# A sort inside the first graph layer: a row's edge as the innermost index of its one-hots and payloads, and the loop over node columns written out

## The chip, the cores and the metric

The kernel runs on one core of one Trainium2 chip. The metric is the device time of one execution in microseconds (us).

## The reference

Four graph layers run one after another on x (3125 nodes, 128 channels) over the same 103125 edges; each one's output is added to its input and layer-normed. `src` and `dst` are the edges' ends, sorted by `dst`. Cut to what matters here:

```
L0: ef  = relu(edge_attr @ We1 + be1) @ We2 + be2;  ef *= sigmoid(ts @ Wt + bt)
    msg = relu([x[src], ef] @ Wn1 + bn1) @ Wn2 + bn2
    out = segment_sum(msg, dst) + x
L1: attn = q[src] . k[dst] / 4 + silu(len @ We1 + be1) @ We2 + be2;  attn *= cut(len)
    softmax over the edges of one src, out = segment_sum(attn * v[dst], src), @ Wo + bo, layer norm
L2: x @ w_self + mean over neighbours of x[src] @ w_neigh
L3: mish of a normed graph convolution
```

The second layer sums over `src`, but the edges come sorted by `dst`. So the kernel sorts them into cells, each of them one window of 64 `dst` nodes and one of 25 columns of `src` nodes, with 128 slots, while the first layer runs.

## The kernel before

Sizes: P = 125 partitions of edges, K = 15 edges of a partition in a step, in G = 5 groups of GK = 3; S = 55 steps; NB = 25 columns of nodes; NW = 49 windows; KR = EDGE_ROW = 18 edges in a row; FIELDS = 5 values carried per edge; SLOTS = 128.

**`rows_of_windows`** runs once, before the first layer. For each window it gathers 128 rows of 18 edges, one row to a partition, and a chain of VectorE operations (L1487 to L1503) writes the five fields of each edge into `pay`, whose index order is (window, edge, field). Each waits for the one before, and nothing else runs.

**`fast_l0`** is the first layer. Its work is written by hand in slots: step s has five, and a stage with a lag works a few groups ahead. TensorE turns the edge features (L1687), multiplies them (L1699, L1705), spreads the times (L1693), multiplies by the edge half of Wn1 (L1712) and adds the messages up by node (L1722). GpSimd issues three indirect gathers per group (`xa_got`, L1956) and one scatter per step (L1965). VectorE adds the gathered node rows (L1888), ScalarE applies relu (L1800). Every engine runs its own in-order program, with semaphores between. The steps that the hand-written ends don't cover are in a hardware loop (`eng.Fori`), one step to an iteration.

One window of the sort rides on each of steps 1 to 49. On VectorE: in slot 0 `member`, a one-hot of an edge's node column (L1897), and its running count `upto` (L1901); in slot 1 `carried`, `member` times the payload (L1908); in slot 3 the rank is picked out into `place` (L1914, L1917); in slot 4 `at_slot`, the one-hot of the place among 128 slots (L1922). TensorE, at the top of the next step, ahead of all its other work (`fill`, L1748), multiplies 18 pairs, one for each edge k of a row:

```
for k in range(KR):
    ins_ = pe.matmul(slots_ps, at_slot[:, k, :], carried[:, k, :, :].rearrange("p c b -> p (c b)"), ...)
```

with `at_slot[:, k, :]` (128 values side by side) as the stationary operand and `carried[:, k]` (125 values side by side) as the moving one.

**`attend_by_cells`** is the attention of the second layer. A body per node column j runs over 13 groups of cells, with the late half of the work of j - 1 and j - 2 in it. `iterations` writes out j = 0 to 3, then a hardware loop of 10 iterations with two j in each, then the last ones:

```
for j in range(4):
    body(j, j % 2, j // 2)
with eng.Fori(0, (NB - 5) // 2) as m:
    body(m * 2 + 4, 0, m + 2)
    body(m * 2 + 5, 1, m + 2)
for j in range(NB - 1, NB + 2):
    body(j, j % 2, j // 2)
```

Of the kernel before, what the change touches and what calls it, by code (L numbers as in the profile page):

```python
# [8 lines left out]
BF16 = mybir.dt.bfloat16  # L9
F16 = mybir.dt.float16  # L10
I32 = mybir.dt.int32
ALU = mybir.AluOpType
# [14 lines left out]
SLOTS = 128  # L27
EDGE_ROW = 18
FIELDS = 5
# [10 lines left out]
def bcast(ap, n):  # L40

    return ap.unsqueeze(2).to_broadcast([ap.shape[0], ap.shape[1], n])


def rows(ap, a):

    return ap.unsqueeze(1).to_broadcast([ap.shape[0], a, ap.shape[1]])
# [1345 lines left out]
def rows_of_windows(g, lay):  # L1393
# [7 lines left out]
    KR = EDGE_ROW  # L1401
# [5 lines left out]
    gathered = g.rows_gathered  # L1407
    sbl = lambda name, shape, dt=F32: lay.enter_context(g.sbuf(name, shape, dt))
    t["slot_len"] = sbl("slot_len", [SLOTS, 3, NB, NW], BF16)
    t["pay"] = pay = sbl("pay", [SLOTS, NW, KR, FIELDS], BF16)  # L1410
    t["group"] = group = sbl("group", [SLOTS, NW, KR], BF16)
    with ExitStack() as ph:
        sb = lambda name, shape, dt=F32: ph.enter_context(g.sbuf(name, shape, dt))
# [49 lines left out]
        def _(dve):  # L1463
# [19 lines left out]

            dve.wait_ge(gathered, 16 * NW)
            src, dst, length = (got[:, :, i * KR:(i + 1) * KR] for i in range(3))
            field = lambda c: pay[:, :, :, c:c + 1].rearrange("p v k o -> p v (k o)")
            link(dve.tensor_scalar(quot[:], src, 1.0 / NB, None, ALU.mult))  # L1487
            link(dve.tensor_copy(ints[:], quot[:]))
            link(dve.tensor_copy(quot[:], ints[:]))
# [84 lines left out]
def slots(eng, S, slot, ahead, first=2, stop=None):  # L1574

    stop = S - 1 if stop is None else stop
    for n in range(-ahead, 0):
        slot(-1, n + G)
    for s in range(first):
        for i in range(G):  # L1580
            slot(s, i)
    with eng.Fori(first, stop) as s:
        for i in range(G):
            slot(s, i)
    for s in range(stop, S):
        for i in range(G):
            slot(s, i)
# [16 lines left out]
def fast_l0(g):  # L1604
# [6 lines left out]
    KR = EDGE_ROW  # L1611
# [3 lines left out]
    with ExitStack() as ph:  # L1615
# [12 lines left out]
        out_rows = sb("out_rows", [R, W])  # L1628
        begin, member = sb("begin", [SLOTS, NB, KR], BF16), sb("member", [SLOTS, NB, KR], BF16)
        upto, placed = sb("upto", [SLOTS, NB, KR], BF16), sb("placed", [SLOTS, NB, KR])  # L1630
        place, at_slot = sb("place", [SLOTS, KR], BF16), sb("at_slot", [SLOTS, KR, SLOTS], BF16)
        carried = sb("carried", [SLOTS, KR, FIELDS, NB], BF16)
        slots_sb, rows_sb = sb("slots_sb", [SLOTS, FIELDS * NB]), sb("rows_sb", [FIELDS * NB, SLOTS], BF16)
        ea_ps, h1_ps, ts_ps, ef_ps = ps("ea_ps"), ps("h1_ps"), ps("ts_ps"), ps("ef_ps")
        pre_ps, sum_ps, row_ps = ps("pre_ps"), ps("sum_ps"), ps("row_ps")
# [45 lines left out]
        def _(pe):  # L1681
# [61 lines left out]
            def fill(w):  # L1743
                pe.wait_ge(carried_ready, w + 1)
                pe.wait_ge(picked, w + 1)
                pe.wait_ge(at_ready, w + 1)
                for k in range(KR):
                    ins_ = pe.matmul(slots_ps, at_slot[:, k, :], carried[:, k, :, :].rearrange("p c b -> p (c b)"),  # L1748
                                     start=(k == 0), stop=(k == KR - 1))
                ins_.then_inc(slotted, 1)  # L1750

# [102 lines left out]
        def _(dve):  # L1854
# [49 lines left out]
            def carry(w):  # L1904
                dve.wait_ge(member_ready, w + 1)
                wait_count(dve, slotted, w)
                payload = t["pay"][:, bass.ds(w, 1), :, :].rearrange("p o k c -> p (o k) c")
                dve.tensor_tensor(carried[:],  # L1908
                                  member[:].rearrange("p b k -> p k b").unsqueeze(2).to_broadcast([SLOTS, KR, FIELDS, NB]),
                                  payload.unsqueeze(3).to_broadcast([SLOTS, KR, FIELDS, NB]), ALU.mult).then_inc(carried_ready, 1)  # L1910

            def places(w):
                dve.wait_ge(ranked, w + 1)
# [5 lines left out]
            def to_slots(w):  # L1919
                dve.wait_ge(place_ready, w + 1)  # L1920
                wait_count(dve, slotted, w)
                dve.tensor_tensor(at_slot[:], rows(t["count_b"][:], KR), bcast(place[:], SLOTS), ALU.is_equal)\  # L1922
                    .then_inc(at_ready, 1)

            def slot(s, i):
# [17 lines left out]
            dve.memset(begin[:, :, 0:1], 0.0).then_inc(begun, 1)  # L1943
            dve.wait_ge(begun, 2)
            dve.memset(out_rows[:], 0.0)
            slots(dve, S, slot, G, 2, NW + 1)
            nodes_out(S - 1, 0, 0)

# [81 lines left out]
def attend_by_cells(g, q2, kv, total, peaks):  # L2030
# [17 lines left out]
    with ExitStack() as ph:  # L2048
# [33 lines left out]
        TALLIES = -(-NC // PAIR)  # L2082
        block = ph.enter_context(nc.Block())

        def iterations(eng, body):

            for j in range(4):
                body(j, j % 2, j // 2)  # L2090
            with eng.Fori(0, (NB - 5) // 2) as m:
                body(m * 2 + 4, 0, m + 2)
                body(m * 2 + 5, 1, m + 2)
            for j in range(NB - 1, NB + 2):
                body(j, j % 2, j // 2)

        def has(j):
# [13 lines left out]
        def _(sp):  # L2111
# [27 lines left out]
                    load(j + 1, 0)  # L2139
                    load(j + 1, 1)  # L2140

            iterations(sp, body)
            for b in two:
                sp.wait_ge(tally_stored[b], 16 * len(range(b, NB, 2)))

# [1 line left out]
        def _(pe):  # L2147
# [96 lines left out]
                    if slot == 2 and has(j - 1):  # L2244
                        peaks_spread(j - 1, 1 - b)

            iterations(pe, body)

        @block.scalar
        def _(act):  # L2250
# [54 lines left out]
                        if d % PAIR == PAIR - 1 or d == NC - 1:  # L2305
                            tally_done(*late, twos if b and slot >= LATE else twos - 1)

            iterations(act, body)

        @block.vector  # L2310
        def _(dve):
# [111 lines left out]
                    if c == NC - 1:  # L2423
                        score_first(j, b)

            iterations(dve, body)

        @block.gpsimd
        def _(pool):
            def keep_weights(j, b, c):  # L2430
                n = j * NC + c
                m = len(cells(c))
                pool.wait_ge(weight_ready, j + 1)
                wait_count(pool, summed, n - 1)
                pool.sem_inc(pool_tick, 1)
                pool.tensor_copy(msg[(b + c) % 2][:, 0:m, C:W], weight[b][:, cells(c)[0]:cells(c)[-1] + 1, :]).then_inc(weight_kept, 1)  # L2436

            def body(j, b, twos):
                for slot, c, late, later in steps(j, b):
                    if late:  # L2440
                        keep_weights(*late)

            iterations(pool, body)
    g.clear_semaphores()


# [284 lines left out]
```

## Time and profile before

| | |
|---|---|
| median of 3 runs | 4045.19 us (4013.89 to 4082.74) |
| profiled execution | 4042.53 us |
| its span, first to last instruction | 4040.8 us |
| TensorE busy | 3039.3 us, 75% |
| VectorE busy | 2385.5 us, 59% |
| GpSimd busy | 1486.5 us, 37% |
| ScalarE busy | 1405.4 us, 35% |

The span has five stretches: up to 340 us loading, layout and the rows of the windows; 340 to 1940 us the first layer with the sort; 1940 to 2115 us its end and q, k, v; 2115 to 3610 us the attention by cells; then the last two layers. PE is TensorE's matmuls, PEld its weight loads, DVE VectorE, ACT ScalarE, POOL GpSimd, SP SyncE. An engine's busy share says little by itself, since it is an average over these stretches.

### The profile page before, as it was taken

To read this page: it belongs to the slowest core of one execution; us is meant where nothing else is said; L and a number is where in the kernel's file an instruction comes from. 1 tells how busy PE (TensorE), PEld (TensorE's weight loads), DVE (VectorE), ACT (ScalarE), POOL (GpSimd) and SP (SyncE) were. 2 spreads that over 40 slices of the span, in tenths; PEclk is the share of its full clock that TensorE was granted. 3 is DMA by queue.
4 is the path that set the end of the run, shared out by engine and by line. 5 is a ranking of instruction groups with operands and counts; after the bars stand their busy time and mean duration, and the time that the engine had idled before them with its cause. 6 is when DMAs were issued, how large, how long until landed. Compare 5 with 4: busy or idle time off the path is not lost. (4 is left out here: it accounts for less than half of the span.)

```text
span 4040.8 us, 65142 instructions
## 1 busy us (share of the span) xinstructions
PE 3039.3 (75%) x19436; PEld 2182.2 (54%) x19436; DVE 2385.5 (59%) x4680; ACT 1405.4 (35%) x2790; POOL 1486.5 (37%) x1278
## 2 busy tenths in 40 slices
PE   0006989889899998989229999988988888972771
PEld 0003555555555555555128777777877777761441
DVE  3123656656656565563526777677777777866316
ACT  1002433434333343343114444444444444531001
POOL 1045888888888888887100000000000000000000
PEclk9997878887878788787666877787788788886885
DMA  2202222222222222222031121111121121202350
GB/s 51 47 22 77 53 51 55 52 52 54 53 52 54 52 54 52 53 54 56 26 97 67 69 83 57 69 70 70 69 82 58 69 84 57 83 25 87 113 199 17
DMA packets 185484, 256.98 MB, mean 64 GB/s; under 512 B 93833, under 2 KB 148266, under 8 KB 184092
## 3 DMA queue, kind: packets, MB, share of 16 engines
q1 hardware_dynamic: 113292, 196.98, 14.5%
q0 software_dynamic: 71968, 57.04, 6.4%
q8 instruction: 138, 2.26, 0.2%
q14 instruction: 86, 0.70, 0.1%
HBM read 217.35 MB, written 35.66 MB: 63 GB/s over the span
## 5 line engine op out<-in xcount | busy, mean ns | idle before, releaser
L1956 POOL DMA_INDIRECT xa_got<-xa_table,xa_slot x825 | 1238.0, 1501 | 330.5 <-issue 213.1
L2436 POOL COPY msg<-weight 128x32 f32<-128x32 f32 (+1 forms) x325 | 101.9, 314 | 1582.1 <-PE sum_bank L2210 1337.8
L2255 ACT ACTIVATE hid<-len_ps,L_gnn_be 128x512 f32<-128x512 f32 (+1 forms) x325 | 215.3, 663 | 702.0 <-PE len_ps L2152 701.5
L2210 PE MATMUL sum_bank<-msg,to_src_f 128*125 128x136 f32 x2450 | 453.9, 338 | 0.0
L2328 DVE TENSOR_TENSOR prod<-k_ps,q_cell 128x512 f32<-128x512 f32 (+1 forms) x325 | 214.1, 659 | 321.1 <-PE k_ps L2170 290.4
L1882 DVE SCALAR_TENSOR_TENSOR efT<-ef_ps,L_gnn_be,gateT 128x375 f32<-128x375 f32 x275 | 166.5, 605 | 388.6 <-PE ef_ps L1705 387.6
L2210 PEld LDWEIGHTS sum_bank<-msg,to_src_f 128*125 128x125 f32 x2450 | 387.8, 230 | 0.0
L2181 PE MATMUL bias_ps<-L_gnn_We_T,hid 128*128 128x8 f32 x2450 | 383.1, 282 | 0.0
L2181 PEld LDWEIGHTS bias_ps<-L_gnn_We_T,hid 128*128 128x128 f32 x2450 | 373.4, 232 | 6.2 <-issue 6.2
L1712 PE MATMUL pre_ps<-Wn_edge,efT 128*125 128x128 f32 x1650 | 301.8, 327 | 0.8 <-DVE xa_got L1888 0.8
L1699 PE MATMUL h_ps<-eaT,L_gnn_We 64*128 64x375 f32 x550 | 296.7, 625 | 0.7 <-ACT eaT L1784 0.6
L1722 PE MATMUL sum_ps<-msg,onehot 125*64 125x132 f32 x1650 | 291.0, 322 | 0.5 <-ACT msg L1800 0.5
L1705 PE MATMUL ef_ps<-h1T,L_gnn_We 128*128 128x375 f32 x550 | 269.4, 577 | 18.1 <-DVE efT L1882 17.7
L1794 ACT ACTIVATE h1T<-h_ps,L_gnn_be 128x375 f32<-128x375 f32 x275 | 158.9, 578 | 342.4 <-PE h_ps L1699 342.3
L1800 ACT ACTIVATE msg<-xa_got 125x384 f32<-125x384 f32 x275 | 143.8, 523 | 379.1 <-DVE xa_got L1888 378.2
L1712 PEld LDWEIGHTS pre_ps<-Wn_edge,efT 128*125 128x125 f32 x1650 | 242.4, 220 | 58.4 <-issue 54.5
L1888 DVE TENSOR_TENSOR xa_got<-pre_ps,xa_got 125x384 f32<-125x384 f32 x275 | 152.5, 555 | 190.9 <-PE pre_ps L1712 159.3
L2160 PE MATMUL q_ps<-q,from_src 125*128 (+1 forms) x2450 | 243.9, 257 | 0.0
L1722 PEld LDWEIGHTS sum_ps<-msg,onehot 125*64 125x64 f32 x1650 | 211.7, 157 | 40.9 <-issue 16.0
L2160 PEld LDWEIGHTS q_ps<-q,from_src 125*128 125x128 bf16 x2450 | 177.0, 115 | 94.6 <-issue 76.3
L2357 DVE TENSOR_TENSOR msg<-v_ps,weight 128x512 f32<-128x512 f32 (+1 forms) x325 | 211.9, 652 | 23.9 <-PE v_ps L2197 23.0
L1789 ACT ACTIVATE gateT<-ts_ps,L_gnn_bt 128x375 f32<-128x375 f32 x275 | 157.6, 573 | 192.7 <-PE ts_ps L1693 192.5
(357 smaller groups left out, 5078.8 us busy)
## 6 DMA issues: line engine op xcount, KB each, us to landing
counts_in<-counts_dram SPq DMA_DIRECT2D x50, 784.0 KB, 4.9
ea<-in_edge_attr_dram SPq DMA_DIRECT2D x275, 93.8 KB
src_row<-cell_rows SPq DMA_DIRECT2D x25, 896.0 KB, 4.3
dst_row<-cell_rows SPq DMA_DIRECT2D x25, 896.0 KB, 6.0
counts_dram<-tally SPq DMA_DIRECT2D x25, 784.0 KB
src_row<-cell_rows SPq DMA_DIRECT2D x25, 672.0 KB, 4.1
dst_row<-cell_rows SPq DMA_DIRECT2D x25, 672.0 KB, 5.7
xa_got<-xa_table,xa_slot POOLq DMA_INDIRECT x825, 3.3
```

What stands on the lines that cost most here:

```text
L1699: pe.matmul(h1_ps[:, 0:GK * P], t["L0_gnn_We1"][:], flat(eaT, i), start=True, stop=True)\
L1705: pe.matmul(ef_ps[:, 0:GK * P], t["L0_gnn_We2"][:], flat(h1T, i), start=True, stop=True)\
L1712: ins = pe.matmul(pre_ps[0:P, k * C:(k + 1) * C], efT[:, i * GK + k, :], t["Wn1_edge"][:], start=True, stop=True)
L1722: ins = pe.matmul(sum_ps[0:R, 0:C + 4], onehot[:, k, :], msg[:, k, :], start=(k == 0), stop=(k == K - 1))
L1882: dve.scalar_tensor_tensor(out=flat(efT, i), in0=ef_ps[:, 0:GK * P], scalar=t["L0_gnn_be2"][:, 0:1], in1=flat(gateT, i), op0=ALU.add, op1= ...
L1956: pool.indirect_dma_start(out=xa[:, k, :], out_offset=None, in_=g.xa[:, :], in_offset=bass.IndirectOffsetOnAxis(ap=xa_slot[:, k:k + 1], ax ...
L2160: ins_ = pe.matmul(q_ps[:, i * C:(i + 1) * C], from_src[(b + c) % 2][:, i * SLOTS:(i + 1) * SLOTS], q2[:, bass.ds(j, 1), u, :].rearrange(" ...
L2181: ins_ = pe.matmul(bias_ps[b][:, v * H:(v + 1) * H], hid[(b + c) % 2][:, i * SLOTS:(i + 1) * SLOTS], t["L1_gnn_We2_T"][:], start=False, st ...
L2210: ins_ = pe.matmul(sum_ps, to_src_f[r][:, i, :], msg[r][:, i, :], start=(v == 0), stop=(v == NW - 1))
L2255: act.activation(hid[(b + c) % 2][:, 0:wide(c)], len_ps[:, 0:wide(c)], ACT.Silu, bias=t["L1_gnn_be1"][:, 0:1])\
L2328: dve.tensor_tensor(prod[:, 0:wide(c)], k_ps[:, 0:wide(c)], q_sb[(b + c) % 2][:, 0:wide(c)], ALU.mult)\
L2357: dve.tensor_tensor(msg[r][:, 0:m, 0:C].rearrange("p k (h d) -> p k h d", h=H), v_ps[:, 0:m * C].rearrange("p (k h d) -> p k h d", k=m, h= ...
```

## The change

In the first layer the tiles of the sort get the edge index k as their innermost one:

- `pay` from (window, edge, field) to (window, field, edge);
- `carried` from (edge, field, column) to (field, column, edge), so that its product reads `member` in the order in which it lies;
- `at_slot` from (edge, slot) to (slot, edge). Its comparison reads a new tile `slot_of` (slot, edge) that holds the slot's number 18 times over, filled once by a copy at the start of `fast_l0`, and `place` with the edge innermost;
- `fill` now takes `at_slot[:, :, k]` and `carried[:, :, :, k]`: both operands of each of the 18 matmuls are read with a step of 18 elements of bf16 (36 bytes).

In the attention the hardware loop is gone: every engine's program has all 27 bodies one after another, with constants in place of loop registers. Sizes, counts of instructions of each kind and their order stay.

```
-    t["pay"] = pay = sbl("pay", [SLOTS, NW, KR, FIELDS], BF16)
+    t["pay"] = pay = sbl("pay", [SLOTS, NW, FIELDS, KR], BF16)
...
-            field = lambda c: pay[:, :, :, c:c + 1].rearrange("p v k o -> p v (k o)")
+            field = lambda c: pay[:, :, c:c + 1, :].rearrange("p v o k -> p v (o k)")
...
-        place, at_slot = sb("place", [SLOTS, KR], BF16), sb("at_slot", [SLOTS, KR, SLOTS], BF16)
-        carried = sb("carried", [SLOTS, KR, FIELDS, NB], BF16)
+        place, at_slot = sb("place", [SLOTS, KR], BF16), sb("at_slot", [SLOTS, SLOTS, KR], BF16)
+        carried, slot_of = sb("carried", [SLOTS, FIELDS, NB, KR], BF16), sb("slot_of", [SLOTS, SLOTS, KR], BF16)
...
-                    ins_ = pe.matmul(slots_ps, at_slot[:, k, :], carried[:, k, :, :].rearrange("p c b -> p (c b)"),
+                    ins_ = pe.matmul(slots_ps, at_slot[:, :, k], carried[:, :, :, k].rearrange("p c b -> p (c b)"),
...
-                payload = t["pay"][:, bass.ds(w, 1), :, :].rearrange("p o k c -> p (o k) c")
-                dve.tensor_tensor(carried[:],
-                                  member[:].rearrange("p b k -> p k b").unsqueeze(2).to_broadcast([SLOTS, KR, FIELDS, NB]),
-                                  payload.unsqueeze(3).to_broadcast([SLOTS, KR, FIELDS, NB]), ALU.mult).then_inc(carried_ready, 1)
+                payload = t["pay"][:, bass.ds(w, 1), :, :].rearrange("p o c k -> p (o c) k")
+                dve.tensor_tensor(carried[:], member[:].unsqueeze(1).to_broadcast([SLOTS, FIELDS, NB, KR]),
+                                  payload.unsqueeze(2).to_broadcast([SLOTS, FIELDS, NB, KR]), ALU.mult).then_inc(carried_ready, 1)
...
-                dve.tensor_tensor(at_slot[:], rows(t["count_b"][:], KR), bcast(place[:], SLOTS), ALU.is_equal)\
+                dve.tensor_tensor(at_slot[:], slot_of[:], rows(place[:], SLOTS), ALU.is_equal)\
...
+            dve.tensor_copy(slot_of[:], bcast(t["count_b"][:], KR)).then_inc(begun, 1)
+            dve.wait_ge(begun, 3)
...
-        def iterations(eng, body):
-            for j in range(4):
-                body(j, j % 2, j // 2)
-            with eng.Fori(0, (NB - 5) // 2) as m:
-                body(m * 2 + 4, 0, m + 2)
-                body(m * 2 + 5, 1, m + 2)
-            for j in range(NB - 1, NB + 2):
+        def iterations(body):
+            for j in range(NB + 2):
                 body(j, j % 2, j // 2)
```

## Rows read from the trace of the kernel before

**Rows 1.** Windows over all engines: busy us, instructions, granted clock, DMA share, GB/s
```profile
400.00:800.00 400.00, 360.12 (x1679) 214.68 (x1677) 242.39 (x484) 155.15 (x366) 333.54 (x219) 0.81 0.22 52
464.66:488.86 24.20, 21.71 (x126) 13.18 (x124) 18.47 (x38) 11.19 (x27) 20.54 (x13) 1.00 0.24 54
2329.80:3588.30 1258.50, 1130.58 (x9619) 964.24 (x9618) 940.42 (x2077) 589.01 (x1049) 85.57 (x273) 0.80 0.18 68
```

**Rows 2.** By tile: duration in ns min/median/max, first and last start us
```profile
L1908 DVE TENSOR_TENSOR carried<-member,pay x49: 4167/4194/4215, 381.2 to 1800.3; 128x2250 bf16<-128x2250 bf16 x49
L1922 DVE TENSOR_TENSOR at_slot<-count_b,place x49: 2547/2548/2551, 396.9 to 1812.7; 128x2304 bf16<-128x2304 bf16 x49
L1956 POOL DMA_INDIRECT xa_got<-xa_table,xa_slot x825: 1178/1196/5112, 340.5 to 1934.2; - x165
```

**Rows 3.** Groups of instructions, whole run: busy us, mean ns, idle before
```profile
L1956 POOL DMA_INDIRECT xa_got<-xa_table,xa_slot x825 | 1238.0, 1501 | 330.5 <-issue 213.1 <-DMA l_sums<-zeros 70.1 <-DVE xa_slot L1892 46.8
L1965 POOL DMA_INDIRECT l_sums<-out_rows,node_slot x55 | 83.3, 1515 | 21.5 <-issue 16.2 <-ACT out_rows L1816 5.0 <-DVE xa_slot L1892 0.3
L2346 DVE TENSOR_TENSOR to_src<-count_b,slot_ids 128x512 bf16<-128x512 bf16 x300 | 205.5, 685 | 0.0
L2320 DVE TENSOR_SCALAR from_dst<-dst_row,half 128x512 bf16<-128x512 bf16 x300 | 104.2, 347 | 0.0
```

**Rows 4.** Timeline of one step: start us, us, instruction, idle before it
```profile
1005.84 4.19 DVE L1908 TENSOR_TENSOR carried<-member,pay 128x2250 bf16<-128x2250 bf16 x1
1007.22 3.83 POOL L1956 DMA_INDIRECT xa_got<-xa_table,xa_slot  x1 [0.30 <-issue]
1018.23 2.55 DVE L1922 TENSOR_TENSOR at_slot<-count_b,place 128x2304 bf16<-128x2304 bf16 x1
1019.07 2.77 POOL L1956 DMA_INDIRECT xa_got<-xa_table,xa_slot  x1 [0.30 <-issue]
1020.92 1.19 PE L1748 MATMUL cell_ps<-carried,at_slot 128*128 128x125 bf16 x18 [2.49 <-DVE at_slot L1922]
1033.10 4.20 DVE L1908 TENSOR_TENSOR carried<-member,pay 128x2250 bf16<-128x2250 bf16 x1
```

**Rows 5.** Waits, whole run: us in total, times, longest
```profile
PE cell_ps L1748 <- DVE at_slot L1922: 136.6, 49, 5.2
PE len_ps L2152 <- issue: 29.1, 9, 3.7
```

**Rows 6.** A window inside that step, as in rows 1
```profile
1024.00:1028.00 4.00, 4.00 (x14) 2.38 (x13) 1.23 (x4) 0.94 (x3) 3.20 (x3) 0.50 0.22 51
```

**Rows 7.** Timeline: VectorE's chain in `rows_of_windows`
```profile
273.70 0.62 DVE L1489 CAST quot<-ints 128x882 f32<-128x882 int32 x1
274.36 1.08 DVE L1490 SCALAR_TENSOR_TENSOR over<-quot,edges_got 128x882 f32<-128x882 f32 x1
276.12 2.60 DVE L1493 SCALAR_TENSOR_TENSOR pay<-quot,less 128x882 bf16<-128x882 f32 x1
280.98 1.39 DVE L1496 TENSOR_SCALAR pay<-quot 128x882 bf16<-128x882 f32 x1
```

**Rows 8.** TensorE: a contiguous f32 stationary operand, then windows of L2538 alone (PE, PEld, clock)
```profile
303.40 1.17 PEld L379 LDWEIGHTS xa_out_ps<-Wn_node,xa_turned 128*125 128x125 f32 x10
3791.00:3794.00 3.00, 3.00 (x14) 3.00 (x15) 0.50 0.00 0
3794.00:3800.80 6.80, 6.80 (x31) 6.80 (x31) 0.97 0.01 2
```

**Rows 9.** Timeline: the scores of j = 0, 3 and 24, and one return of the loop
```profile
2162.66 0.62 DVE L2366 SCALAR_TENSOR_TENSOR score<-dots,dot_scale,bias_ps 128x392 f32<-128x392 f32 x1
2329.78 0.62 DVE L2366 SCALAR_TENSOR_TENSOR score<-dots,dot_scale,bias_ps 128x392 f32<-128x392 f32 x1
2582.07 0.38 PE L2152 MATMUL len_ps<-len_row,We 9*128 9x512 bf16 x1 [3.16 <-issue]
3588.32 0.62 DVE L2366 SCALAR_TENSOR_TENSOR score<-dots,dot_scale,bias_ps 128x392 f32<-128x392 f32 x1
```

More of the change, by code:

```diff
@@ L2140, in body @@
                     load(j + 1, 1)
-            iterations(sp, body)
+            iterations(body)
             for b in two:
@@ L2245, in body @@
                         peaks_spread(j - 1, 1 - b)
-            iterations(pe, body)
+            iterations(body)
         @block.scalar
@@ L2306, in body @@
                             tally_done(*late, twos if b and slot >= LATE else twos - 1)
-            iterations(act, body)
+            iterations(body)
         @block.vector
@@ L2424, in body @@
                         score_first(j, b)
-            iterations(dve, body)
+            iterations(body)
         @block.gpsimd
@@ L2441, in body @@
                         keep_weights(*late)
-            iterations(pool, body)
+            iterations(body)
     g.clear_semaphores()
```

## The prediction

> **What bounds the kernel now.** I read the windows by stretch first. In the first layer TensorE is busy 360 of 400 us at a mean granted clock of 0.81, VectorE 242, GpSimd 334 [rows 1]. GpSimd's figure is really full: its 219 instructions each have the 0.30 us of issue before them that the timeline shows, and 333.5 + 219 x 0.30 = 399. So two engines are at their limit, and both have to be costed.
>
> The sort's instructions come 49 times, the first `carried` at 381.2, the last at 1800.3 [rows 2]: 1419.1 / 48 = **29.56 us a step**.
>
> *GpSimd.* A gather takes 1.196 us in the median, but up to 5.1 [rows 2]. The timeline shows why: the gather that starts inside `carried` (ends 1010.03) ends at 1011.05, the one inside `at_slot` (ends 1020.78) at 1021.84 [rows 4]. GpSimd is held until the VectorE operation is over, then finishes in 1.0 us. Over the run the excess is 1238.0 - 825 x 1.196 = 251 us [rows 2, 3], 5.1 a window. A held gather loses the rest of the operation; gathers come every 1.196 + 0.30 = 1.496 us, so an operation of length L costs L - 0.75 in the mean, 4.19 and 2.55 together 5.2: these two explain it all. GpSimd's own period: 15 x 1.496 + 1.8 for the scatter [rows 3] + 5.1 = 29.4 us.
>
> *TensorE.* It runs without a gap except at `fill`, which waits for `at_slot` all 49 times, 2.8 us each [rows 5]; it starts 0.14 us after `at_slot` ends [rows 4]. In a step wholly at full clock the period is 24.20 us, 21.71 of it busy [rows 1]. The step from 1005.84 to 1033.10 takes 27.26 [rows 4]: after the wait the granted clock falls to 0.50 [rows 6], its lower level of 1.2 GHz, and that costs 27.26 - 24.20 = 3.06 us. Other steps stay low for longer; the mean is 29.56.
>
> In the attention TensorE is busy 90% and a column takes 1258.5 / 21 = 59.9 us [rows 1, 9]. The loop returns nine times, and each time TensorE stands for about 3.2 us with nothing but "issue" to wait for [rows 5, 9].
>
> **VectorE's two long operations.** `to_src`, 512 elements, takes 685 ns and `at_slot`, 2304, takes 2548 [rows 2, 3]: (2548 - 685) / 1792 = 1.04 ns an element and 0.15 fixed. `carried`, 2250 elements, would be 2.49 by that and takes 4.19, 1.79 ns an element; it alone of these reads `member` in steps of 18 elements. That penalty goes for certain. Whether the rate also doubles the rows don't settle: no two-source operation on bf16 there has every operand in unit steps. Its bounds are 1.04 ns (L1490, f32, two sources, 1.08 us for 882) and 0.52 (L1489, one source, 0.62 for 882) [rows 7]. I take 0.52, as bf16 with unit steps on L2320 takes 347 ns where 512 elements of `to_src`, one of its inputs repeated, take 685 [rows 3]: `carried` **4.19 to 1.32**, `at_slot` **2.55 to 1.35**. The other end is 2.49 and 2.55.
>
> The Trainium skill ("VectorE: DVE Perf Modes", Mode 2x_1P) says that a two-source operation makes two results a cycle if all operands are 16-bit and step by one, which would give the same 1.3 us; no row here shows it.
>
> GpSimd's holds: for L under 1.5 us the mean is L squared / 2.99, 0.6 each. Its period becomes 22.4 + 1.8 + 1.2 = 25.4 us, so it stops binding and TensorE decides.
>
> **TensorE's `fill`.** Now 18 pairs take 1.19 us at full clock [rows 4], 66 ns a pair. After, both operands step by 36 bytes. The nearest row is L2538, whose stationary operand (125 columns, f32) steps by 25 elements: 31 pairs in 6.80 us, 219 ns, and 14 in 3.00, 214 ns, at half the clock [rows 8]. The contiguous load of the same shape takes 117 ns [rows 8]. So a strided column costs TensorE 219 / 125 = 1.75 ns whatever the clock, near VectorE's 1.79. No row has a strided moving operand; I take the same rate, beside the load: 128 x 1.75 = 224 ns a pair, 4.03 us, **+2.84 us a step**. Bounds: from 0 (the load goes on at 94 ns, the moving operand at its rate) to both one after the other, 443 ns, +6.8 us. I take the middle because rows on two engines agree on the rate.
>
> The Trainium skill ("SBUF — State Buffer", Door 1: The DMA port swizzle) speaks of 16-byte lines, of which an access that goes to a new one each time pays; 36 bytes is beyond one, and the two rates above agree. It speaks against this change's last part and for its first.
>
> **The step after.** 21.71 + 2.84 + 1.35 (TensorE waits out `at_slot`, which follows the step's last addition as now) + clock loss. For the loss I take the 3.06 of the shortest low spell, not the longer ones: the wait is halved, but 4 us of slow pairs follow it, and these lose nothing by the clock. Sum 28.96, against 29.56: **0.60 x 48 = 29 us**.
>
> **The other edits.** The writes to `pay`: three at 2.60 us, two at 1.39 [rows 7]; with rows of 18 side by side 1.08 each: 3 x 1.52 + 2 x 0.31 = 5.2, and up to 6.1 if two reach 0.62. They are on the path alone: **5.5 us**. `slot_of`, once, at most 2.5 us, lies before the first gather, which waits for the cleared table: GpSimd stands 70.1 us for it [rows 3]. Nothing. Were that cover gone, 2.5.
>
> **The loop written out.** At the least the waits go: 29.1 us [rows 5]. More goes with them, as the clock is low after each. The 22 score rows between 2329.78 and 3588.32 [rows 9] give 21 columns: the nine that begin with a return last 62.1 us in the mean (61.4 to 65.1), ten without one 57.5 (54.4 to 61.4), and the two at the ends 64.5 and 60.7. The three columns already written out, between 2162.66 and 2329.78, take 55.7 [rows 9], and show no wait on issue. With the nine at 57.5: 4.6 x 9 = 41; with the ends also somewhat shorter **45 us**. Bounds: 29, and (59.9 - 55.7) x 21 = 88. The other engines' returns lie beside TensorE's. The code is longer, but columns 0 to 2 run straight through new code without a gap, so I cost its loading at nothing; if it stood 3 us per column, it would take back all.
>
> **Sum.** 29 + 5.5 + 45 = 80 us from the profiled execution's 4042.5: 3962.5. The median of the runs is 2.7 above that execution: **3965 us**, ratio 0.98.
>
> **Rivals.**
>
> *TensorE doesn't pay for the stride.* The pairs stay near 66 ns. For: the strided row is f32, whose contiguous load takes 117 ns, and a bf16 load of 128 columns takes less, so they may be read in another way. Against: VectorE's 1.79 is on bf16 with just this step. Then 21.71 + 1.35 + a loss of some 3 = 26.1, and GpSimd's 25.4 is next. 29.56 - 26.3 = 3.2 x 48 = 155 us, with the other 50: 3838; with the loop at 88, 3795. The Trainium skill ("TensorE: Matmul & The Clock Gate", Weight-path perf modes) has a fast weight load for 128 columns that aren't f32, in four chunks of 32, "packed or strided"; by that the load would not be the bound, and what it says touches only one of the two operands. No row shows it strided. Chance 0.34.
>
> *The strided fill becomes the bound of the layer.* Load and stream don't overlap, 443 ns a pair: 21.71 + 6.8 + 1.35 + 3.06 = 32.9 us a step, 3.4 x 48 = 161 us lost, less 50: 4155, slower. It decides against the change from the point at which the step is 50 / 48 = 1.0 us over the old, a pair at 305 ns, and by over 2% from 400 ns. For: TensorE has no other slack, every 0.1 us is paid 49 times, and a long weak stretch could also hold the clock low, 5 us a step and not 3. Chance 0.12.
>
> *VectorE doesn't double its rate.* `carried` 2.49, `at_slot` 2.55: GpSimd 24.2 + 1.7 + 1.8 = 27.7, TensorE 21.71 + 2.84 + 2.55 + 3.06 = 30.2, 29 us lost, 50 gained: 4024, no change. Chance 0.08.
>
> My forecast has 0.46.
>
> **Range and chances.** Between any two executions some 1% lies by itself (4014 to 4083), so that about 2% is what a measurement of this kernel can tell. The forecast's own range is 3915 to 4010. To hold 8 in 10 it has to take in most of the first rival and the third: **3815 to 4090**. Faster by over 2% means under 3964: the first rival whole, and not quite half of the forecast's case with a little of the rest: 0.34 + 0.19 = 0.53. Slower by over 2% (over 4126): 0.09. Within: 0.38.
>
> **What would show it.** `carried` at 1.3 us and `at_slot` at 1.35; no gather over 2.6 us, and GpSimd with real gaps in the first layer, waiting for TensorE's chain; L1748's 18 pairs at 4.0 us, its wait at 1.3 us; a step of 29.0; `pay`'s writes at 1.08; no wait on issue at L2152, columns of 57 to 58 us. I am wrong if L1748 stays at 1.2 us (far faster) or goes over 7 (slower), if TensorE's clock in the first layer leaves the 0.8 region in either way, or if TensorE had a return of its own loop hidden under `at_slot`: up to 2.5 us could be there unseen, and would then keep the wait at 2.5 us, 1.1 x 48 = 53 us.

## The result, and the profile after

The changed kernel is **slower**: 4251.6 us median (4244.6 to 4264.1) against 4040.4 (4013.9 to 4082.7) on the same chip, ratio **1.055, 95% interval 1.049 to 1.061**. The prediction was 3965 us, range 3815 to 4090. The profiled execution took 4247.7 us, its span 4245.9.

First by tile, the duration in ns (min/median/max) with the first and the last start; these answer to [rows 2].

```profile
L1908 DVE TENSOR_TENSOR carried<-member,pay x49: 1320/1322/1325, 376.8 to 2059.8; 128x2250 bf16<-128x2250 bf16 x49
L1921 DVE TENSOR_TENSOR at_slot<-slot_of,place x49: 1347/1348/1351, 388.8 to 2076.7; 128x2304 bf16<-128x2304 bf16 x49
L1957 POOL DMA_INDIRECT xa_got<-xa_table,xa_slot x825: 1178/1195/2342, 333.5 to 2184.8; - x165
L1748 PEld LDWEIGHTS cell_ps<-carried,at_slot x882: 139/143/166, 390.2 to 2081.9; 128*128 128x128 bf16 x177
L1748 PE MATMUL cell_ps<-carried,at_slot x882: 397/408/414, 390.3 to 2082.1; 128*128 128x125 bf16 x177
```

All that was said of VectorE and GpSimd is there: 1.32 and 1.35 us, and no gather over 2.34 us. But the step, (2059.8 - 376.8) / 48, is **35.06 us** where 29.56 was before and 28.96 was forecast. 5.50 x 48 = 264 us were lost in the first layer.

The group of gathers (busy us, mean ns, idle before and what ended it) shows that GpSimd, at its limit before [rows 3], now stands idle for VectorE's indices. The wait at `fill` (us in total, times, longest) is half of that in [rows 5].

```profile
L1957 POOL DMA_INDIRECT xa_got<-xa_table,xa_slot x825 | 1047.4, 1270 | 752.0 <-DVE xa_slot L1892 498.2
```

```profile
PE cell_ps L1748 <- DVE at_slot L1921: 63.2, 49, 1.3
```

So TensorE sets the step alone. Its windows (us; busy us and instructions of PE, PEld, DVE, ACT and POOL; granted clock; DMA share; GB/s): most of the layer, then four parts of one step.

```profile
400.00:1800.00 1400.00, 1348.35 (x4948) 769.15 (x4948) 570.15 (x1438) 475.04 (x1076) 845.95 (x643) 0.69 0.19 45
1199.25:1203.50 4.25, 4.25 (x19) 2.51 (x19) 0.20 (x2) 0.00 (x0) 3.62 (x3) 0.85 0.22 33
1203.50:1218.50 15.00, 15.00 (x44) 8.47 (x43) 5.89 (x16) 5.30 (x13) 6.98 (x6) 0.50 0.13 31
1221.00:1232.00 11.00, 10.21 (x56) 6.18 (x55) 6.95 (x16) 5.37 (x12) 7.82 (x8) 1.00 0.27 69
```

The granted clock was 0.82 in the same stretch of before and is 0.69. This step is one of the shorter ones, 1232.50 - 1199.25 = 33.25 us. The 18 pairs run first, and the clock falls while they still run (0.85 in the mean); then 15 us of matmuls run at 0.50, the level of 1.2 GHz, and the end of the step at 1.00, 2.4 GHz. TensorE's timeline shows what that does to one and the same instruction, ahead of the pairs, behind them, and at the step's end:

```profile
1194.06 0.90 PE L1699 MATMUL h_ps<-eaT,L_gnn_We 64*128 64x375 f32 x2
1197.07 0.89 PE L1722 MATMUL sum_ps<-msg,onehot 125*64 125x132 f32 x6
1199.25 4.28 PE L1748 MATMUL cell_ps<-carried,at_slot 128*128 128x125 bf16 x18 [1.29 <-DVE at_slot L1921]
1203.46 1.61 PE L1699 MATMUL h_ps<-eaT,L_gnn_We 64*128 64x375 f32 x2
1209.31 1.58 PE L1722 MATMUL sum_ps<-msg,onehot 125*64 125x132 f32 x6
...
1227.30 0.90 PE L1699 MATMUL h_ps<-eaT,L_gnn_We 64*128 64x375 f32 x2
...
1232.50 4.28 PE L1748 MATMUL cell_ps<-carried,at_slot 128*128 128x125 bf16 x18 [1.29 <-DVE at_slot L1921]
```

The pairs take 4.28 us, 238 ns each (1.19 us for 18 before, [rows 4]). At full clock a step would be 21.71 + (4.28 - 1.19) + 1.29 = 26.1 us. The other **9.0 us are the clock**: a mean of 0.69 between the two levels means that (1 - 0.69) / 0.5 = 62% of 35.06 us, 21.7 us, run at the low one (an estimate).

The rest went as forecast. VectorE's chain ahead of the layer (start us, us) answers to [rows 7]:

```profile
275.92 1.08 DVE L1493 SCALAR_TENSOR_TENSOR pay<-quot,less 128x882 bf16<-128x882 f32 x1
279.25 1.07 DVE L1496 TENSOR_SCALAR pay<-quot 128x882 bf16<-128x882 f32 x1
283.24 0.63 DVE L1500 CAST pay<-edges_got 128x882 bf16<-128x882 f32 x1
```

In the attention the scores of j = 0 to 24 are now, by tile:

```profile
L2359 DVE SCALAR_TENSOR_TENSOR score<-dots,dot_scale,bias_ps x25: 622/623/623, 2417.6 to 3792.5; 128x392 f32<-128x392 f32 x25
```

(3792.5 - 2417.6) / 24 = 57.3 us a column against (3588.32 - 2162.66) / 24 = 59.4 [rows 9]: 51 us saved. Together 264 - 51 - 6 = 207 us; the medians differ by 211.

### The profile page after: what moved, and what is told of

The parts are those of the page before. It is cut to its first block and busy times, and to the rows that moved or that the text cites. A ratio compares the mean times of both kernels' runs of the same rounds, so it can differ in the third digit from the quotient of the medians.

```text
span 4245.9 us, 62398 instructions
## 1 busy us (share of the span) xinstructions
PE 3368.7 (79%) x19436; PEld 2333.2 (55%) x19436; DVE 2192.1 (52%) x4681; ACT 1425.4 (34%) x2790; POOL 1326.0 (31%) x1278
## 5 line engine op out<-in xcount | busy, mean ns | idle before, releaser
L1957 POOL DMA_INDIRECT xa_got<-xa_table,xa_slot x825 | 1047.4, 1270 | 752.0 <-DVE xa_slot L1892 498.2
L2429 POOL COPY msg<-weight 128x32 f32<-128x32 f32 (+1 forms) x325 | 112.3, 346 | 1520.3 <-PE sum_bank L2203 1275.7
L1712 PE MATMUL pre_ps<-Wn_edge,efT 128*125 128x128 f32 x1650 | 348.6, 364 | 0.0
L1699 PE MATMUL h_ps<-eaT,L_gnn_We 64*128 64x375 f32 x550 | 346.4, 721 | 0.7 <-ACT eaT L1784 0.6
L1722 PE MATMUL sum_ps<-msg,onehot 125*64 125x132 f32 x1650 | 327.0, 350 | 0.5 <-ACT msg L1800 0.5
L1712 PEld LDWEIGHTS pre_ps<-Wn_edge,efT 128*125 128x125 f32 x1650 | 283.2, 253 | 67.7 <-issue 51.6
L1705 PE MATMUL ef_ps<-h1T,L_gnn_We 128*128 128x375 f32 x550 | 310.4, 657 | 3.2 <-DVE efT L1882 3.2
L1722 PEld LDWEIGHTS sum_ps<-msg,onehot 125*64 125x64 f32 x1650 | 239.1, 173 | 46.7 <-issue 28.8
L1748 PE MATMUL cell_ps<-carried,at_slot 128*128 128x125 bf16 x882 | 209.7, 408 | 63.2 <-DVE at_slot L1921 63.2
L2153 PE MATMUL q_ps<-q,from_src 125*128 125x128 f16 x2450 | 240.1, 254 | 0.0
```

The source lines that it names most:

```text
L1699: pe.matmul(h1_ps[:, 0:GK * P], t["L0_gnn_We1"][:], flat(eaT, i), start=True, stop=True)\
L1705: pe.matmul(ef_ps[:, 0:GK * P], t["L0_gnn_We2"][:], flat(h1T, i), start=True, stop=True)\
L1712: ins = pe.matmul(pre_ps[0:P, k * C:(k + 1) * C], efT[:, i * GK + k, :], t["Wn1_edge"][:], start=True, stop=True)
L1722: ins = pe.matmul(sum_ps[0:R, 0:C + 4], onehot[:, k, :], msg[:, k, :], start=(k == 0), stop=(k == K - 1))
L1748: ins_ = pe.matmul(slots_ps, at_slot[:, :, k], carried[:, :, :, k].rearrange("p c b -> p (c b)"), start=(k == 0), stop=(k == KR - 1))
L1957: pool.indirect_dma_start(out=xa[:, k, :], out_offset=None, in_=g.xa[:, :], in_offset=bass.IndirectOffsetOnAxis(ap=xa_slot[:, k:k + 1], ax ...
```

## The experiments

At first I held one theory (W in the expectations): the clock is lost by the long weak stretch at the head of a step, the wait and then the slow pairs, so that it hangs on their place. Its rivals put the loss elsewhere: in VectorE's new pace, which leaves TensorE as the bound (R: the clock falls whenever TensorE has no other engine to wait for), or in the strided operands as such, wherever their pairs stand. From e9 on the theory has a narrower form, D in the expectations: the wait and the slow pairs right behind it count together, by how long they last without a break. S there is the rival that the sum of slow pairs counts, T that the strided reads do it and a plain wait doesn't.

Steps are worked out as above, from the first and the last `carried`; clock is the mean granted clock of 400 to 1600 us (1800 for those marked \*). Head of a step: TensorE's wait, then `fill`'s pairs right behind it. In e3 the wait is 1.3 us in some steps and up to 2.3 in others, in e11 1.29 and 0.60 by turns.

| kernel | head of a step, us | step us | clock | median us | ratio, 95% |
|---|---|---|---|---|---|
| before | 2.5 + 1.2 | 29.56 | 0.82\* | 4040.4 | 1 |
| after | 1.3 + 4.3 strided | 35.06 | 0.69\* | 4251.6 | 1.055 (1.049 to 1.061) |
| e1_sort_only | 1.3 + 4.3 strided | 35.08 | 0.69\* | 4301.4 | 1.061 (1.054 to 1.067) |
| e2_loop_only | 2.5 + 1.2 | 29.61 | 0.82\* | 4000.5 | 0.986 (0.980 to 0.993) |
| e3_stationary | 1.3 or more + 1.3 | 28.73 | 0.83\* | 3997.0 | 0.986 (0.980 to 0.993) |
| e4_moving | 2.5 + 4.2 strided | 37.45 | 0.64\* | 4252.6 (4076 to 4426) | none |
| e5_pairs | 1.3 + 1.2 | 24.95 | 0.97 | **3777.9** | **0.932 (0.928 to 0.936)** |
| e6_spread | 0.5 + 0.9, five more of 0.9 | 26.19 | 0.94 | 3823.0 | 0.942 (0.938 to 0.947) |
| e7_late | no wait; 4.3 strided | 29.09 | 0.83 | 4003.4 | 0.988 (0.980 to 0.997) |
| e8_pairs_late | no wait; 1.2 | 25.30 | 0.91 | 3787.8 | 0.936 (0.931 to 0.940) |
| e9_halves | 1.3 + 2.2 strided, 2.2 late | 35.67 | 0.67\* | 4292.8 | 1.062 (1.058 to 1.067) |
| e10_longer_wait | 4.4 + 2.1 contiguous | 37.44 | 0.64\* | 4370.7 | 1.082 (1.078 to 1.086) |
| e11_nine_first | 1.3 or 0.6 + 2.2 strided, three of 0.9 | 35.04 | 0.67 | 4253.0 | 1.054 (1.045 to 1.062) |
| e12_nine_last | 0.5 + 0.9, 0.9, 0.9, then 2.2 | 27.09 | 0.93 | 3863.4 | 0.954 (0.945 to 0.962) |

**The two parts of the change.** `e1_sort_only` keeps the loop of the attention, `e2_loop_only` has the loop written out and nothing else.

```diff
 e1: the change, but iterations(eng, body) with its Fori as in the kernel before
 e2: the kernel before, but
+        def iterations(body):
+            for j in range(NB + 2):
+                body(j, j % 2, j // 2)
```

> The sort's new layout alone, with the loop of the attention as before. Before runs at 4040 us, the full change at 4252. Both theories below put the whole loss here: the step of the first layer at 35.1 us (29.56 before) and the attention at 59.4 us a column, so 4300 us. Theory W (weak stretch): the 4.3 us of strided pairs cost 3.1 us a step themselves and keep TensorE's granted clock at its lower level for 17 to 24 us after each, mean clock near 0.69. Theory R (release): the clock falls like that in every step in which TensorE has no other engine to wait for; the strided pairs cost only their 3.1 us. If instead the written-out loop had moved something into the first layer, the step would be back near 29 us.

> The attention's loop written out alone. If the gain seen there (57.3 against 59.4 us a column) is the loop's own, 3985 to 3995 us and no wait on issue at the first product of a column. If it came from the slots that the first layer stored, no gain: 4040 us. The first layer stays at 29.6 us a step.

The whole loss is the sort's: a step of 35.08 us, 6.1% slower. The loop alone gives 1.4%, 53 us from its run of before, 4053; the interval, 0.980 to 0.993, is clear of no change. Together 248 - 53 = 195 us, and 211 were measured for the whole change: they add up, within the 1% that lies between executions.

**The two operands.** `e3_stationary` has only the new `at_slot`, so TensorE's stationary operand is strided and its moving one is not; `e4_moving` is the other way round.

```diff
 e3: the kernel before, but at_slot [SLOTS, SLOTS, KR], slot_of, and
+                    ins_ = pe.matmul(slots_ps, at_slot[:, :, k], carried[:, k, :, :].rearrange("p c b -> p (c b)"),
 e4: the change, but the old at_slot and the old loop, and
+                    ins_ = pe.matmul(slots_ps, at_slot[:, k, :], carried[:, :, :, k].rearrange("p c b -> p (c b)"),
```

> Only at_slot in the new layout: the stationary operand is strided, the moving one contiguous, VectorE's at_slot at 1.35 us and carried still 4.19. In the changed kernel the strided load takes 143 ns where 99 stood before, the matmul 408 where 220 stood, so the moving operand should be the dear one: here 18 pairs in 1.6 to 2.0 us (by my prediction's rate of 1.75 ns a column it would be 4.0). Theory W: no long weak stretch, clock 0.8 or above, step 27.5 to 29 us, 3940 to 4010 in all. Theory R: GpSimd is held less (3.4 + 0.6 us), its own period is 28.3 us, TensorE waits 1.35 us less, so the clock should fall nearly as in the full change: step over 31 us, 4100 or more.

> Only pay and carried in the new layout: the moving operand is strided, the stationary one contiguous, carried at 1.32 us, at_slot still 2.55. Theory W: 18 pairs in 4.3 us, 239 ns each, the clock as low as in the full change or lower (the wait of 2.5 us is back as well), step 35 to 36 us, 4300 to 4350 in all. Theory R: about the same. If load and stream share the blame, the pairs take about 150 ns and the step is near 31 us.

TensorE's timelines, a full-clock step of e3 and a step of e4:

```profile
1233.22 1.31 PE L1749 MATMUL cell_ps<-carried,at_slot 128*128 128x125 bf16 x18 [1.29 <-DVE at_slot L1923]
```

```profile
1188.01 4.21 PE L1748 MATMUL cell_ps<-carried,at_slot 128*128 128x125 bf16 x18 [2.49 <-DVE at_slot L1921]
```

The moving operand is the dear one, 4.21 / 18 = 234 ns a pair; the strided load makes it 73 ns, 1.31 us for 18 where 1.6 to 2.0 was expected. The four executions of e4 took 4076, 4251, 4254 and 4426 us, so it has no ratio. Its step and clock are those of the slowest, the profiled one. The 350 us between the ends, if all lost in the first layer, are 7.3 us a step, so the fastest, with the very same head, ran at some 30 us a step (an estimate), where 35 to 36 was expected; its mean clock over the whole span was 0.811, that of the slowest 0.725. So e4 shows the price of a pair, and not a fixed price of its head. e3's window, clock 0.83, shows GpSimd as the bound, as `carried` still takes 4.2 us and holds it: 1162.85 us busy with 779 instructions, and 779 x 0.30 of issue, make 1397 of 1400.

```profile
400.00:1800.00 1400.00, 1281.26 (x6022) 759.08 (x6022) 822.11 (x1747) 555.73 (x1312) 1162.85 (x779) 0.83 0.23 54
```

**VectorE's gain without TensorE's stride.** `e5_pairs` keeps the old order of indices, so that TensorE's operands lie side by side again, and doubles each repeated value (`pay2`, `place2`), so that on VectorE every innermost pair of elements steps by one. `e8_pairs_late` has `fill` at the end of slot 0 besides.

```diff
+                dve.tensor_copy(pay2[:], bcast(payload, 2)).then_inc(pay_ready, 1)
...
+                dve.tensor_copy(place2[:], bcast(place[:], 2)).then_inc(paired, 1)
...
-                dve.tensor_tensor(at_slot[:], rows(t["count_b"][:], KR), bcast(place[:], SLOTS), ALU.is_equal)\
+                dve.tensor_tensor(at_slot[:].rearrange("p k (a b) -> p k a b", b=2),
+                                  t["count_b"][:].rearrange("p (a b) -> p a b", b=2).unsqueeze(1).to_broadcast([SLOTS, KR, SLOTS // 2, 2]),
+                                  place2[:].unsqueeze(2).to_broadcast([SLOTS, KR, SLOTS // 2, 2]), ALU.is_equal)\
 and carried likewise, 26 columns for 25, from a member_k that carry makes in its order; the loop written out
```

> The loop written out, and VectorE's two operations at the double rate with TensorE's operands contiguous as in the kernel before: at_slot and carried keep the edge as the outer index, and the factor that repeats along a row is stored as pairs, so that every operand steps by one inside a pair. Computes the same. VectorE: carried 1.3 to 1.4 us (26 columns in place of 25), at_slot 1.35, two small operations more. Pairs of TensorE at 66 ns. This separates the theories: theory W (the strided pairs hold the clock low) gives a clock of 0.8 or above in the first layer and a step of 26 to 27.5 us, 3850 to 3900 us in all. Theory R (the clock falls whenever TensorE is the bound) gives a clock near 0.69, a step of 31 to 32 us, 4070 to 4120.

> The kernel of pairs with its contiguous fill also at the end of slot 0: no wait of TensorE for at_slot and no slow pairs. Theory W: no cause left that brings the clock down in the first layer, TensorE could run a step in 21.7 us, and GpSimd's 25.5 to 26 us bounds it: 3800 to 3850 us. Theory R: the clock falls without any wait, step 28 us or more, 3900 and above.

By tile and by window, e5:

```profile
L1915 DVE TENSOR_TENSOR carried<-member_k,pay x49: 1377/1378/1380, 393.9 to 1591.5; 128x2340 bf16<-128x2340 bf16 x49
L1932 DVE TENSOR_TENSOR at_slot<-count_b,place x49: 1347/1348/1351, 405.1 to 1605.7; 128x2304 bf16<-128x2304 bf16 x49
L1751 PE MATMUL cell_ps<-carried,at_slot x882: 217/220/223, 406.6 to 1608.2; 128*128 128x125 bf16 x177
```

```profile
400.00:1600.00 1200.00, 1090.78 (x5958) 656.68 (x5957) 727.18 (x1874) 534.08 (x1297) 966.50 (x767) 0.97 0.26 62
```

VectorE does the same two operations at the same rate as in the change, TensorE waits the same 1.3 us, and the clock is 0.97 and not 0.69. So VectorE's new pace is not what lowers it. GpSimd is again at its limit (966.5 + 767 x 0.30 = 1197 of 1200 us), at 24.95 us a step, where the prediction had 25.4; so R, in which TensorE has to be the bound, isn't settled by e5 but by e6 below. **This version beats both kernels**, 0.932, and by more than the 3850 to 3900 us expected of it. e8, with no wait of TensorE at `fill` and no slow pair, isn't faster (25.30 us a step), and its clock is 0.91: something lowers it there too, in small measure, that neither theory names. GpSimd bounds e8 as well, 969.24 + 758 x 0.30 = 1197 of 1200 us, so that this costs little.

**The same 18 slow pairs in other places.** `e6_spread` has them in six parts of three through slot 0, `e7_late` in one piece at its end.

```diff
 e6, slot() of TensorE:
                 on(first, s, i, 3, S)
+                part(s, i, 0)
                 on(turn, s, i, 4, S)
+                part(s, i, 1)
 and so on; part(s, i, j) issues fill's pairs 3 * j to 3 * j + 2
 e7:
-                if i == 0:
-                    in_window(fill, s, 2, NW)
                 ...
                 on(add_up, s, i, 0, S)
+                if i == 0:
+                    in_window(fill, s, 2, NW)
```

> The full change, with the 18 strided pairs in six parts of three, one behind each stage of slot 0, in place of all at its top. The same work, the same 4.3 us of slow pairs, the same wait. Theory W in its strong form (what holds the clock low is one long weak stretch): clock back to 0.8, step 28.5 to 30 us, 3940 to 4010 us in all. Theory R, or a theory W in which only the sum of slow work counts: no change, clock 0.69, step 35 us, 4250.

> The full change, with the 18 strided pairs at the end of slot 0, behind its other work, so that at_slot is ready when they start and TensorE's wait of 1.3 us is gone; the stretch of slow pairs stays whole. If the slow pairs alone bring the clock down, the step loses only the wait: 33.5 to 34.5 us, 4190 to 4230. If it takes the wait and the slow pairs together, the clock stays up more often and the step is 28 to 31 us, 3920 to 4060.

The window of e6:

```profile
400.00:1600.00 1200.00, 1178.48 (x5686) 691.93 (x5685) 669.16 (x1648) 532.85 (x1238) 940.20 (x739) 0.94 0.25 60
```

The same instructions with the same operands, 0.85 to 0.88 us for three, and 26.19 us a step where the change has 35.06. TensorE is busy 1178 of 1200 us and is the bound, at a clock of 0.94: R has fallen. Most of the 48 steps last 25.3 us, which is 21.71 + 3.1 + the wait of 0.5, the others 27.4. So the strided operands as such cost what their pairs take, 3.1 us a step, and little more; that rival has fallen too. The other 9 us come of where the pairs stand. e6 gained more than theory W gave it (28.5 to 30 us a step).

In one piece, but without the wait in front of them (e7), the pairs cost about half of that: 29.09 - 21.71 - 3.1 = 4.3 us. That is its profiled execution, the fastest of four (3961 to 4045 us); by the median, 43 us above it, it would be some 5 us (an estimate).

**How much of it, and is it the stride?** Two halves, and a plain wait in the pairs' place. `e10_longer_wait` is e5 with three more reductions on VectorE ahead of `at_slot`, whose result nobody reads.

```diff
 e9:  part(s, i, 0) at the top of slot 0, part(s, i, 1) at its end, nine pairs each
 e10: e5_pairs, and in to_slots
+                for n in range(3):
+                    dve.tensor_reduce(idle_out[:], placed[:].rearrange("p b k -> p k b"), AX, ALU.max).then_inc(idled, 1)
+                    dve.wait_ge(idled, w * 3 + (n + 1))
```

> The whole change, with its 18 strided pairs of matmuls in two parts: nine at the top of slot 0, behind the wait for at_slot, and nine at the slot's end. In one piece behind the wait they gave 35.06 us a step at a granted clock of 0.69 and 4252 us; in six parts of three 26.19 us, 0.94 and 3823 us; in one piece at the slot's end 29.09 us, 0.83 and 4003 us. Theory D (what counts is how long the slow pairs run without a break behind the wait, and less of it costs less): 2.2 us of them behind a wait of about 1.3 us gives 27 to 30 us a step, a clock of 0.82 to 0.92 and 3870 to 4020 us. Rival S (what counts is the sum of the slow pairs in the slot, and the six parts helped for another reason): 34 to 35 us a step, 0.70 and 4210 to 4260 us.

> The kernel of e5_pairs, whose TensorE reads only contiguous operands, with three reductions of about 1 us each ahead of at_slot on VectorE that write a scratch tile, so that TensorE waits some 4.3 us at the top of each step in place of 1.3. The contiguous pairs take about 66 ns, so a step at full clock is about as long as the change's, 26 to 28 us. Theory D in its wide form (a wait and slow strided pairs are alike, both are time in which TensorE streams few columns, and 5.6 us of the two together lower the clock): the granted clock falls to about 0.70 and a step to 31 to 35 us, 4080 to 4250 us. Rival T (the strided reads do it themselves, and a plain wait of this length does not): a clock of 0.85 or more, 26 to 28 us a step, 3830 to 3920 us.

e10, windows of the layer, then of one step: the wait, behind the pairs, and the step's end.

```profile
400.00:1800.00 1400.00, 1234.10 (x4631) 721.48 (x4631) 682.12 (x1571) 446.47 (x1006) 767.69 (x601) 0.64 0.17 42
1193.90:1198.20 4.30, 0.00 (x0) 0.00 (x0) 4.20 (x5) 0.66 (x2) 3.39 (x4) 0.78 0.30 56
1200.40:1223.00 22.60, 22.60 (x65) 12.79 (x66) 9.07 (x25) 7.71 (x18) 9.68 (x9) 0.50 0.14 37
1224.00:1231.00 7.00, 7.00 (x38) 4.12 (x38) 4.21 (x11) 3.52 (x7) 4.19 (x4) 1.00 0.18 45
```

And TensorE's timeline there:

```profile
1193.01 0.89 PE L1726 MATMUL sum_ps<-msg,onehot 125*64 125x132 f32 x6
1198.27 2.05 PE L1752 MATMUL cell_ps<-carried,at_slot 128*128 128x125 bf16 x18 [4.37 <-DVE at_slot L1936]
1200.25 1.61 PE L1703 MATMUL h_ps<-eaT,L_gnn_We 64*128 64x375 f32 x2
```

A wait of 4.4 us, with no strided operand in the kernel's `fill`, does what the change does, and more: 3.1 us more of waiting made the step 37.44 - 24.95 = 12.5 us longer, the 3.1 included. T has fallen: the low level of the clock is no property of strided reads. It ran to 4371 us and 37.44 us a step, beyond the 4250 and 35 that D gave it at most, since the granted clock is 0.64 and not 0.70.

e9 was a miss for D's own number (27 to 30 us): with half of the pairs taken from the head, a step is no shorter, 35.67. By itself it speaks for S, the sum of slow pairs; but it had changed two things, the piece at the head and a second piece at the end. So the last two runs parted these.

```diff
 e11: nine pairs at the top of slot 0, then three parts of three
 e12: three parts of three, the first behind on(first, ...), then nine at the slot's end
```

> The whole change, with nine of the 18 strided pairs at the top of slot 0, behind the wait for at_slot, and the other nine in three parts of three later in the slot. Nine at the top and nine together at the slot's end gave 35.67 us a step at a granted clock of 0.67 and 4293 us; six parts of three gave 26.19 us, 0.94 and 3823 us. Theory D (the wait of 1.3 us with the 2.2 us of strided pairs right behind it lowers the clock, whatever becomes of the rest): 33 to 36 us a step, a clock of 0.67 to 0.72, 4170 to 4300 us. Rival S (the sum of strided pairs that stand in pieces longer than three counts, and half of it is half the harm): 28 to 31 us a step, 0.8 to 0.9, 3930 to 4060 us.

> The same pieces as in e11_nine_first in the other order: three parts of three through the first half of slot 0, the first of them ahead of the only wait, and nine together at the slot's end, where TensorE waits for nothing. Theory D (a piece of nine harms only behind a wait): 26 to 28 us a step, a granted clock of 0.88 to 0.95, 3820 to 3910 us. Rival S (a piece of nine does its harm wherever it stands): as e11_nine_first, whichever time that has; with 18 in one piece at the slot's end 29.09 us a step and 0.83 were measured, so 28 us or more.

Timelines of e11 (twice) and of e12, the pairs alone:

```profile
1180.83 2.22 PE L1749 MATMUL cell_ps<-carried,at_slot 128*128 128x125 bf16 x9 [1.29 <-DVE at_slot L1931]
...
1223.27 2.22 PE L1749 MATMUL cell_ps<-carried,at_slot 128*128 128x125 bf16 x9 [0.60 <-DVE at_slot L1931]
```

```profile
1207.83 0.85 PE L1749 MATMUL cell_ps<-carried,at_slot 128*128 128x125 bf16 x3 [0.47 <-DVE at_slot L1931]
...
1215.16 2.24 PE L1749 MATMUL cell_ps<-carried,at_slot 128*128 128x125 bf16 x9
```

And windows of e11: its first nine pairs, what follows up to the next nine, those, and the end of that step.

```profile
1180.83:1183.05 2.22, 2.22 (x10) 1.25 (x10) 0.19 (x2) 0.00 (x0) 1.92 (x2) 0.87 0.27 36
1183.05:1223.20 40.15, 39.62 (x115) 21.98 (x115) 13.91 (x35) 12.36 (x27) 22.07 (x18) 0.50 0.17 39
1223.27:1225.49 2.22, 2.22 (x10) 1.24 (x10) 0.20 (x2) 0.00 (x0) 1.92 (x2) 0.50 0.12 29
1231.00:1250.00 19.00, 19.00 (x94) 11.29 (x93) 11.36 (x30) 9.01 (x21) 13.13 (x11) 0.93 0.21 57
```

The same pieces in the other order: 35.04 us a step against 27.09, 4253 us against 3863. S would have made them alike and has fallen. Nine pairs right behind a wait of 1.3 us do as much harm as all 18 (35.06), whether the other nine follow in threes or in one piece. But the harm isn't the same in each step: behind the 1.3 + 2.2 us at 1180.83 the clock is low for 40 us, to the next head; that one starts low, waits only 0.6 us, and in the same step the clock comes back. From the eleventh step on e11 goes on by such turns. e12 has steps of 25.4 us and some of up to 32.2, so its shorter head lowers the clock at times too.

## Why the prediction was wrong

**Right, by its own steps.** `carried` 1.32 and `at_slot` 1.35 us, to the hundredth; but the rows for the double rate (L1489, L2320) are of operations with one source, so that 0.52 ns for two sources was a choice between two bounds. It came out. GpSimd's holds and its period: it stopped binding, and in e5, where it binds again, the step was 24.95 for the 25.4 worked out. The Trainium skill ("SBUF — State Buffer", SBUF: two separate sides) has a VectorE operation with two SBUF inputs and a GpSimd instruction that reads SBUF exclude each other; the longest gather fell from 5112 to 2342 ns with these operations' length, which agrees. `fill`: 4.28 us for 4.03, and the wait 1.29 for 1.35. `pay`: 10.58 us of writes became 4.93, 5.7 us for 5.5. The loop: 51 us for 45.

**The step that failed: the clock loss of 3.06 us a step in "The step after".** It was 9.0. The sum was made with the loss of the shortest low spell in the trace, taken over to a step whose head is longer, with the reason that slow pairs "lose nothing by the clock". That is so of the pairs themselves: in e11 nine take 2.22 us at 1180.83, with the clock at 0.87, and 2.22 us at 1223.27, with the clock at 0.50. What runs behind them loses. Two things should have stopped me:
- The mean of the kernel before stood in the same rows: 29.56 - 24.20 = 5.4 us a step, not 3.06. With it the sum is 31.3 us a step, about 4075 us, no change: inside the range, but no longer a gain. Even this is no clean price of the clock, since GpSimd alone needed 29.4 us a step there, and 9.0 stood in no row of before.
- I took the halved wait as a relief. For the clock the head counts as one piece, wait and slow pairs together: 2.5 + 1.2 us became 1.3 + 4.3. The prediction did name a clock that leaves the 0.8 region as a sign of being wrong, and it went to 0.69.

With 9.0 for 3.06 the prediction's own sum gives 28.96 + 5.9 = 34.9 us a step, 285 us more than 3965: 4250, as measured.

The rate of a strided operand was right only in its result. I took 1.75 ns a column from a strided f32 load, for the load and the moving operand alike. The moving one has it (234 ns for 125 columns in e4, 1.87 each); the strided bf16 load does not, 143 to 150 ns beside 98, and hides. So the first rival was half right, on the load. On this the Trainium skill ("TensorE: Matmul & The Clock Gate", Weight-path perf modes) was the better guide, with a fast load for 128 columns that aren't f32, packed or strided. The trace agrees in so far as this load didn't bound the pair (73 ns in e3); it was slower than the contiguous one all the same.

**The rivals.** The first, that TensorE wouldn't pay, is what e5 made true by another way: 3778 for its 3795 to 3838. The second, slower, had the right sign and named the mechanism in a half-sentence ("a long weak stretch could also hold the clock low, 5 us a step and not 3"), but hung its price on 443 ns a pair. Its two thresholds were worked out a little low: by the prediction's own terms 50 us are lost again at 315 ns a pair and not at 305, and 2% more at about 410 and not at 400; nothing hangs on it. A clock rival of its own, with before's 5.4 us as its floor, was what the list lacked. The third didn't occur.

**What stays open.** What exactly the chip measures at such a head. A wait and slow pairs act alike in e10 and the change, and e9 and e11 show that 1.3 + 2.2 us do as much harm as 1.3 + 4.3 while e5's 1.3 + 1.2 do almost none; 4.3 us of slow pairs without a wait in front (e7) do half. Why 9 pairs more at the head add nothing wasn't tried further, nor was e6 with e5's operands. That a head costs 37.45 us a step in one execution of e4, and by the times far less in another, isn't explained; nor is the clock of 0.91 in e8. In the kernel before, e2, e3, e5 and e8 GpSimd sets the step, so a low clock of TensorE may there fill time that would be idle anyway, and their clocks don't compare with those of the others as prices do.

## What to carry to other kernels

A layout that speeds one engine can slow the operand of another: when VectorE wants the repeated index innermost, double the repeated value so that pairs step by one, and leave TensorE's moving operand contiguous (e5: the same 1.35 us, and 66 ns a pair rather than 238). When a change lengthens a piece in which TensorE waits or streams slowly, cost what the piece does to the matmuls behind it, from the mean loss that the trace shows at the least, with waits and slow work added together; breaking the piece up (e6) gave back 9 us a step at no other price.

## What the runs showed of the hardware

- A moving bf16 operand of 125 columns at a step of 36 bytes costs 234 to 238 ns a pair in runs of 18 (e4, the change), the contiguous one 66 to 67 at full clock (before, e5) and 114 at 0.50 (e10, 2.05 us for 18). The strided one costs the same at both levels (e11: nine take 2.22 us at 0.87 and at 0.50).
- A bf16 load of 128 columns at that step takes 143 to 150 ns in the median, and 98 when contiguous (e5), under the 219 ns of a pair with a strided f32 load of 125 [rows 8].
- TensorE's clock went from a mean of 0.97 (e5) to 0.64 (e10) by 3.1 us more of waiting per step, and from 0.69 (the change) to 0.94 (e6) by breaking up 4.3 us of slow pairs. The Trainium skill ("TensorE: Matmul & The Clock Gate", HAM oscillation — how this bites in real kernels) describes a kernel that waits ahead of each chunk of matmuls and starts each of them at the low clock; e10's row at 1200.4 shows it here.
- Each of the nine returns of the attention's loop cost some 51 / 9 = 5.7 us (an estimate that puts the whole gain down to them), of which the wait on issue was 3.2 [rows 5]; written out, columns run at 57.0 (e11) to 58.4 us (e5), with the loop at 59.3 (e3) to 59.9 (e1). Behind such a return the clock is low: 0.53 in 2582.07 to 2592 us of the kernel before.
